# An LSTM and snake convolution kernel: fused weights computed in the last steps of the recurrence, and ScalarE's recurrence loop written out

### What is the reference?

```
x = x + L0(gn(x))       # gn: normalized over 16 groups of channels
    # L0: y = x as 8*64 sequences of 64 steps (f) of 32 channels
    #   for each direction: g = W_ih y_f + b + W_hh h   (4 x 16 gates)
    #     c = sigmoid(f)*c + sigmoid(i)*tanh(g);  h = sigmoid(o)*tanh(c)
    #   out = W_lin [h_fwd, h_bwd] + b_lin
x = x + L1(gn(x))
    # L1: s  = conv3x3(x, conv_w) + conv_b
    #     dx, dy = two offset branches: depthwise 3x3, batchnorm, relu, 1x1
    #     ax, ay = samples of x at the offsets, times dscx_w / dscy_w (9 taps)
    #     relu(batchnorm(fus_w [s, ax, ay]))          # fus_w: 1x1, 96 -> 32
```

### Which lines change?

The fusion steps leave the linear stage. Seven of them stand between the half steps of the last group of the recurrence, in banks 0, 1, 2 and 3, the last two behind the last `gates_h`, all before TensorE waits for the recurrence's results. The ninth tap of the convolution and the bias column share banks 0 and 1 with the sampling weights, at column 288 (`FUSED_AT`). ScalarE's loop over 16 steps becomes 64 steps written out, with constants in its waits, and it waits for the fusion's semaphore twice instead of three times.

```diff
@@ ScalarE
-            with act.Fori(0, S // ACT_UNROLL) as it:
-                for st in range(ACT_UNROLL):
-                    act_step(st % UNROLL, it * ACT_UNROLL + (st + 1))
+            for st in range(S):
+                act_step(st % UNROLL, st + 1)
 
             for a in range(2):
                 act.wait_ge(fuse_mm, a + 1)
                 nc.scalar.activation(wc[:, a, :], ps[a][:, 0:K * C], ACT.Copy, scale=-1.0).then_inc(fuse_ev, 1)
-            act.wait_ge(fuse_mm, 3)
             for n in range(3):
                 m = min(4, K - 4 * n) * P
-                last = nc.scalar.activation(of[:, K * P + 4 * P * n:K * P + 4 * P * n + m], ps[(2, 3, 6)[n]][:, 0:m], ACT.Copy)
-            nc.scalar.activation(cbias, ps[6][:, P:P + 1], ACT.Copy).then_inc(fuse_ev, 1)
+                at = FUSED_AT if n == 2 else 0
+                last = nc.scalar.activation(of[:, K * P + 4 * P * n:K * P + 4 * P * n + m], ps[(2, 3, 0)[n]][:, at:at + m], ACT.Copy)
+            nc.scalar.activation(cbias, ps[1][:, K * C:K * C + 1], ACT.Copy).then_inc(fuse_ev, 1)
@@ TensorE
-            for st in range(UNROLL):
-                pe_step(st, S - UNROLL + st + 1, NG if st < GROUP else None)
+            FUSED = (2, 3, 0)
             def fuse(t):
+                at = FUSED_AT if t == K - 1 else (t % 4) * P
+                mm(ps[FUSED[t // 4]][:, at:at + P], cw_s[:, t, :], fus_s, start=(t % 4 == 0 and t < K - 1), stop=(t % 4 == 3))
+                if t == K - 1:
+                    mm(ps[1][:, K * C:K * C + 1], fus_s, vecs[:, V_CONVB:V_CONVB + 1], start=False, stop=False)
                 for a in range(2):
                     last = mm(ps[a][:, t * C:(t + 1) * C], dsc_s[:, a, t, :], f23_s[:, a, :], start=(t == 0), stop=(t == K - 1))
                     if t == K - 1:
                         last.then_inc(fuse_mm, 1)
-                mm(ps[(2, 3, 6)[t // 4]][:, (t % 4) * P:(t % 4 + 1) * P], cw_s[:, t, :], fus_s, start=(t % 4 == 0),
-                   stop=(t % 4 == 3))
-
+            for st in range(GROUP):
+                pe_step(st, S - UNROLL + st + 1, NG)
             pe.wait_ge(conv_in, 16 * 7)
+            taps = 0
+            for st in range(GROUP, UNROLL):
+                for b in range(2):
+                    gates_h(b, st, S - UNROLL + st + 1)
+                    if (st, b) != (GROUP, 0):
+                        fuse(taps)
+                        taps += 1
+            while taps < K:
+                fuse(taps)
+                taps += 1
             pe.wait_ge(h_stored, 2 + NG - 1)
             pe.wait_ge(h_last, 1)
             for n in range(NCH):
                 pe.wait_ge(x1_ready, 2 * n + 2)
                 mm(ps[4 + n % 2], wlin_s, seq[:, n * 4 * SEQ:(n + 1) * 4 * SEQ], start=True, stop=True).then_inc(lin_ready, 1)
-                if 1 <= n <= K:
-                    fuse(n - 1)
-            mm(ps[6][:, P:P + 1], fus_s, vecs[:, V_CONVB:V_CONVB + 1], start=False, stop=True).then_inc(fuse_mm, 1)
```

More of the change, by code:

```diff
@@ L187, in build @@
         UNROLL = 2 * GROUP
-        ACT_UNROLL = 2 * UNROLL
         HATS = 9
@@ L214, in build @@
         RC = NCH // ROUNDS
+        FUSED_AT = K * C
         block = ctx.enter_context(nc.Block())
```

### Where does the old version spend its time?

The page is one execution under the profiler, slowest core; times in us unless marked ns, Lnnn a source line. Parts: engine busy times, 40 slices in busy tenths (PEclk is TensorE's granted clock), DMA queues, the critical chain, the costliest instruction groups (busy, mean ns, idle before and its releaser), DMA issues.

```text
span 894.1 us, 61283 instructions
## 1 busy us (share of the span) xinstructions
PE 772.6 (86%) x27560; PEld 604.2 (68%) x27560; DVE 615.6 (69%) x1136; ACT 478.8 (54%) x980; POOL 249.4 (28%) x284
## 2 busy tenths in 40 slices
PE   0588888887959999959977999999999999999970
PEld 0365655554527777742257899999989999999970
DVE  4466656665461222246676898989889999999984
ACT  0344444441021111126565787878877787878754
POOL 1122222210000000000023444454445555554533
PEclk9999999997569999989999999999999999999995
DMA  8200000000000000000000000000000000000006
GB/s 222 84 3 1 0 1 0 0 1 1 1 3 4 4 4 3 4 4 1 1 4 3 0 0 0 0 0 0 0 0 0 0 0 0 0 0 0 0 1 188
DMA packets 4061, 11.96 MB, mean 13 GB/s; under 512 B 1391, under 2 KB 1787, under 8 KB 3460
## 3 DMA queue, kind: packets, MB, share of 16 engines
q1 hardware_dynamic: 1716, 4.88, 2.0%
q10 hardware_dynamic: 1522, 4.14, 1.7%
q0 software_dynamic: 768, 2.10, 0.8%
HBM read 6.92 MB, written 4.19 MB: 12 GB/s over the span
## 4 chain that ended last, share of the span: by engine, by line
PE 67%; DVE 11%; ACT 10%; issue 7%; DMA 2%; POOL 1%; ACTq 1%; DVEq 0%; POOLq 0%
PE psum L825 14%; PE psum L878 12%; PE psum L949 11%; PE psum L904 8%; ACT wide L462 6%; PE psum L763 5%; PE psum L896 5%; PE psum L848 3%; PE psum L750 3%; PE psum L805 2%; DVE offs L642 2%; DVE wide L561 2%; DVE wide L564 2%; DMA xs<-in_x_dram 2%; ACT wide L393 2%
## 5 line engine op out<-in xcount | busy, mean ns | idle before, releaser
L462 ACT ACTIVATE wide<-psum 128x512 f32<-128x512 f32 x576 | 299.5, 601 | 13.1 <-PE psum L878 6.0
L878 PE MATMUL psum<-wide,sels 125*32 125x256 bf16 x4608 | 230.2, 274 | 1.6 <-issue 1.0
L949 PE MATMUL psum<-wide 128*32 128x64 f32 x8192 | 193.3, 218 | 2.0 <-issue 2.0
L666 DVE TENSOR_SCALAR wide<-wide 128x1024 f32<-128x1024 f32 x256 | 180.1, 723 | 2.1 <-ACT wide L462 2.0
L949 PEld LDWEIGHTS psum<-wide 128*32 128x32 f32 x8192 | 168.1, 109 | 5.3 <-issue 2.6
L673 DVE COPY wide<-psum 128x1024 f32<-128x1024 f32 x128 | 155.9, 1218 | 2.0
L333 POOL COPY wide<-offs 125x256 bf16 (+1 forms) x64 | 27.1, 423 | 438.5 <-DVE offs L642 249.1
L325 POOL TENSOR_SCALAR wide<-wide 128x512 f32<-128x512 f32 x64 | 130.3, 2035 | 6.9 <-ACT wide L462 6.9
L825 PE MATMUL psum<-img,offs 32*32 32x512 f32 x3456 | 127.0, 597 | 4.4 <-DVE img L615 4.4
L763 PEld LDWEIGHTS psum<-wide 128*64 128x64 f32 x2048 | 75.6, 138 | 66.7 <-issue 65.6
L825 PEld LDWEIGHTS psum<-img,offs 32*32 32x32 f32 x3456 | 96.8, 104 | 33.7 <-issue 8.2
(11 more groups left out here) (98 smaller groups left out, 816.4 us busy)
## 6 DMA issues: line engine op xcount, KB each, us to landing
xs<-in_x_dram SPq DMA_DIRECT2D x8, 256.0 KB, 10.3
xs<-in_x_dram ACTq DMA_DIRECT2D x8, 256.0 KB, 10.9
out_dram<-wide SPq DMA_DIRECT2D x16, 128.0 KB, 3.5
out_dram<-wide POOLq DMA_DIRECT2D x16, 128.0 KB, 4.1
offs<-in_cw_dram ACTq DMA_DIRECT2D x1, 576.0 KB
sels<-in_sel_dram ACTq DMA_DIRECT2D x1, 562.5 KB
wide<-in_dsc_dram ACTq DMA_DIRECT2D x1, 288.0 KB
offs<-in_dwd_dram ACTq DMA_DIRECT2D x1, 288.0 KB
```

Source lines behind the costliest of these rows:

```text
L462: nc.scalar.activation(hat_tile(par, i), use_bank(par, hat_use(i)).rearrange("p (q n) -> p q n", q=2), ACT.Abs).then_inc(d_read, 1)
L666: nc.vector.tensor_scalar(v, v, 1.0, 1.0, ALU.min, ALU.subtract).then_inc(v_ready, 1)
L878: last = mm(bank[c, e * SL:(e + 1) * SL], sels[:, k, c], oc[0:NROW, par, :], start=(e == 0), stop=(e == 1))
L949: last = mm(ps[O_BANK][C * q:C * q + C, cols], w, v, start=(group == 0), stop=(group == GROUPS - 1))
```

### How long did it take before?

| | |
|---|---|
| median of 3 runs | 897.43 us (894.85 to 897.92) |
| the profiled execution | 896.58 us |
| its span, first to last instruction | 894.1 us |
| TensorE products | 772.6 us busy (86%) |
| VectorE | 615.6 us busy (69%) |
| ScalarE | 478.8 us busy (54%) |
| GpSimd | 249.4 us busy (28%) |

### What did the forecast say?

Bounds: ring latency in the recurrence, TensorE at half clock in the linear stage until fusion ends, then VectorE. Profiled execution 896.58 - 4.1 + 0.9 - 20.6 = 872.8 us; median 0.85 above, 873.6 us, range 870 to 880.

### Did it help?

Run time went down by 2.3%.

| | before | after |
|---|---|---|
| median | 896.80 us (894.85 to 897.92, 4 runs) | 874.96 us (874.49 to 878.54, 4 runs) |
| profiled execution | 896.58 us | 878.54 us |
| span | 894.1 us | 875.5 us |
| mean granted TensorE clock | 0.949 | 0.967 |

The ratio is 0.9767, 95% interval 0.9736 to 0.9799: 21.8 us faster, where 23.8 were forecast (873.6 us, range 870 to 880). The profiled execution after is the slowest of its four, so its sum is 18.6 us of span and not 22.

A forecast was written before the change was run, and what follows sets the result against it.

The forecast's parts named there:

- ScalarE's loop: Recurrence: writing the loop out removes three table loads and a half-clock stretch, 4.1 us less; 2.8 at the low end.
- The dearer load: Rival, recurrence: each table load costs more, 2.17 us, so the gain is 6.5 instead of 4.1, 871.2 us; 4%.
- the starved ScalarE: Rival, written-out loop: ScalarE waits for instruction fetch in each step; at 0.5 us a step 905.6 us; 2%.
- Gives nothing back: Rival, recurrence: loads stay or unrolling gains nothing, so 4.1 us are missing, 877.7 us; 5%.
- Fusion steps between the half steps: Last group of the recurrence: TensorE needs 1.34 us where the ring gives 1.19, 0.9 us more; upper end 6.0.
- The tail: Last `gates_h` to linear stage: remaining fusion and bias column take 3.3 us, covered by TensorE's present wait of 3.47 us.
- Linear stage: Without fusion and at full clock VectorE bounds it: 23.9 us against 44.5, 20.6 us less.
- the first rival: Half clock at the recurrence's end: +2.0 us if from the linear stage's start, worse cases to 879.6 us; together 22%.
- everything after about 270 us (some 620 us) I leave as it is: Stages after the linear stage and the clock trough: taken as unchanged, with 1.5 us either side for the convolution's start.
- the prediction's own sign of being wrong: Among the signs that would show the forecast wrong: a later stage that moves by more than 2 us.

The follow-up runs named there:

- the fusion alone: Changed kernel with ScalarE's 16-step loop put back: 878.58 us against 897.38 for the kernel before.
- Seven added loads: Changed kernel with an eight-step loop on ScalarE, so eight passes and seven more table loads: 884.78 us, ratio 1.0013.
- the loop alone: Kernel before with only ScalarE's loop written out, no fusion moved: 895.15 us against 897.38, ratio 0.9964 (0.9874 to 1.0053).
- all fusion behind: Changed kernel with all nine fusion steps behind the last `gates_h`, none between the half steps: 888.31 us, ratio 1.0061 to before.
- the filler alone: Kernel before with three thrown-away dense products added in TensorE's pause before the linear stage, nothing moved: 879.28 us against 897.72, ratio 0.9802.
- the shift by 64: Changed kernel with 64 empty instructions at the start of TensorE's program: 875.69 us, ratio 0.9832 to before.
- filler with loop written out: Kernel before with ScalarE's loop written out and three thrown-away dense products before the linear stage, no fusion moved: 877.80 us against 895.86.
- the first split kernel: Changed kernel with sampling products behind eight half steps of the last group, the convolution's product back between linear-stage chunks: 876.63 us, ratio 0.9763.

### Why was the prediction right, point by point?

- **The number is closer than the sum.** 872.8 us were forecast for the profiled execution, and it took 878.54, 5.7 more: the recurrence up to the 121st gate tanh +0.8 (3.3 less than before, not 4.1), the last group +1.1, the tail +0.2, the linear stage +1.4, the sampling loop +2.7, the time around the span +0.6, and -1.1 for the earlier start, the output and the rest. The forecast put the median 0.85 us above the profiled execution; it came 3.6 below, since that was the slowest of four. So 4.4 of the 5.7 us did not show, and that the median is within 1.4 us of the forecast is in part luck. The terms that carry the gain held.
- **ScalarE's loop: right.** 4.1 us were forecast for the recurrence; 3.9 were measured by the same intervals, 2.7 of it the loads (the fusion alone against the changed kernel) and the rest the half-clock stretch. Seven added loads and one such stretch cost 6.9 to 7.5 us. The dearer load (2.17 or 2.66 us) is refuted, the starved ScalarE too. "Gives nothing back" is not settled where the fusion is not moved: the loop alone saved 2.2 us of time for 4.0 in the 80 half steps and 3.1 from the first gate tanh to the last.
- **Fusion steps between the half steps: right in kind, the size too small.** The step "0.15 us late in each of the six `gates_h` that follow a `fuse`, 0.9 us in all" measured 0.40 us in each of five, 2.0 us in all. I had taken `gates_h` at 0.48 us, its occupancy before a product of `gates_x`, and `fuse` at 0.86, half of 1.71; they are 0.62 and 0.97. So `fuse` at full clock is here 0.57 of its time at half clock, not 0.50. Between chunks at full clock it was 0.88 us (215.81 to 216.69 in the kernel with three added products), near the 0.86: what an instruction group occupies depends on what follows it.
- **The tail: right,** from the last `gates_h` to the first linear product 3.5 us became 3.7.
- **Linear stage: 23.9 us forecast; 24.0 and 25.3 measured** in the two profiles, the second with a stretch at half clock in its first chunks, the mild case of the first rival (+1.3 of the 2.0 given to it).
- **The reason of that gain was only half in the text.** I priced the stage as "without fusion" and let the clock ride on it. Three products that nobody reads bring 18.4 us without moving the fusion, where the changed kernel brings 20.3 in the same group. The fusion's own work is worth 4 us there and costs 2.0 in the last group; the rest of the stage's gain is the clock. There are two ways to it. With the fusion between the chunks the stage held whichever clock it came in with: 44.5 us from half, 28.2 from full. Without it the stage takes 24.0 us from full clock and about 25.2 from half (25.3 in the changed kernel's first profile, 25.1 with all fusion behind). So it is the absence of the thin products among the chunks that matters most; that fusion steps in the last group also keep the clock full up to the stage is worth 1.3 us more in the stage. It also keeps the fusion steps themselves from running at half clock, as they did with all of them behind, where 15.6 us stood against the 9.6 expected.
- **"everything after about 270 us (some 620 us) I leave as it is": wrong by 2.7 us.** This passes the prediction's own sign of being wrong, a later stage that moves by more than 2 us. The sampling loop takes 409.4 and 409.9 us in the changed kernel's profiles, 406.7 before. The difference lies in its first four double passes, where TensorE pauses and in most of these profiles falls to half clock once more. Windows of the kernel after in that place:

```profile
459.20:463.20 4.00, 2.03 (x110) 1.76 (x98) 1.30 (x3) 0.81 (x2) 2.84 (x3) 1.00 0.02 4
463.20:467.20 4.00, 4.00 (x143) 3.76 (x139) 3.81 (x5) 2.87 (x6) 0.00 (x0) 0.57 0.02 4
```

 The stretch is absent in the profiles of before, the loop alone, the filler alone, the fusion alone and the shift by 64 (406.7 to 408.2 us) and there in all others (409.1 to 411.2). Why TensorE pauses longer before it stays open, and so does why the stretch comes in some kernels and not in others.

### What carries over to other kernels?

Before work is moved off a stage that runs at half clock, put a few dense products into the pause ahead of it: if the time falls, the clock was the cost, and the work's own price is what remains. In a recurrence that is bound by a ring of latencies, TensorE's free time is real, but fill it with full-size products (here 128x128 by 128x128) and leave a margin of a fifth (the half step took 1.59 us against the 1.34 forecast). Look for an ACT_TABLE_LOAD at the head of every ScalarE loop: written out once, it goes.

### What did the runs show of the hardware?

- Thin products do not bring back full clock although TensorE is busy in every record: 100% busy and 0.50 in 206.5 to 221.5 us with all fusion steps in a row; three dense products (128x128 by 128x512) brought it from 0.51 to 1.00, and it then stayed there through the same fusion steps between dense chunks.
- The clock fell in the last group with `gates_h` alone in four of the five profiles that have no product of the fusion there (loop written out, 0.50 from 200.5 us; three added products, 0.51 from 204.9 us; also all fusion behind, and filler with loop written out). In the kernel before it stayed full until after 208.9 us, with the same recurrence as in the kernel with three added products. TensorE's longest pause before the fall in the written-out kernel, where the last group begins, is 1.07 us, the same as in the kernel before. TensorE: Matmul & The Clock Gate in the Trainium skill, "Why this matters for your kernels", warns of idle gaps of some length between bursts; here the clock fell without a long one, and the measurement decides.
- Dense chunks bring full clock back from half within about 3 us (0.53 from 222 to 225 us and 1.00 behind it, with all fusion behind), and within about 5 us with the convolution's 128x128 by 128x128 products among them (the first split kernel, 1.00 from 216.5 us, stage from 211.3). With the thin sampling products among them too they did not while the fusion lasted: 0.50 from 212.4 to 244 us in the kernel before.
- The same kernel has executions 18 us apart (879.52 us at a mean clock of 0.969, the median 897.38 us at 0.945). As the clock has two levels, that is by estimate some 54 and 98 us at half clock (twice the missing share, times the time). That the linear stage is where they differ is inferred from the filler: no execution at the higher clock was profiled.
